# Recomputing w_x from x' in 17 steps of a 64-step scan, with the norm's rows spread by TensorE

**Profile.** How to read it: one execution, slowest core, us unless ns; L and a number is a source line. 1 busy time by engine, 2 the same in 40 slices (tenths; PEclk the granted TensorE clock), 3 DMA queues, 4 the chain that set the end, 5 groups by cost and what they waited for, 6 DMA issues and landing times.

```text
span 1549.2 us, 32885 instructions
## 1 busy us (share of the span) xinstructions
PE 1439.3 (93%) x6385; PEld 985.4 (64%) x6385; DVE 1354.0 (87%) x5717; ACT 1334.8 (86%) x2742; POOL 1131.6 (73%) x1053
## 2 busy tenths in 40 slices
PE   3999999999999999999999999999999999897570
PEld 2666666666666666666666666666666666575350
DVE  4899999999999999999999999999999987796473
ACT  3899999999999999999999999999999987596471
POOL 5777777777777777777777777777777773199875
PEclk9999999999999999999999999999999999999996
DMA  2354545555554455555545455666655544899999
GB/s 93 128 155 156 157 155 157 160 163 163 162 151 158 157 155 156 161 163 163 162 156 152 158 156 187 210 217 217 212 195 177 186 154 151 303 360 417 418 413 375
DMA packets 129324, 305.48 MB, mean 197 GB/s; under 512 B 21888, under 2 KB 22016, under 8 KB 129280
## 3 DMA queue, kind: packets, MB, share of 16 engines
q1 hardware_dynamic: 128560, 304.17, 59.2%
q10 hardware_dynamic: 720, 0.86, 0.2%
HBM read 203.75 MB, written 101.20 MB: 197 GB/s over the span
## 4 chain that ended last, share of the span: by engine, by line
PE 86%; DMA 5%; POOL 2%; issue 2%; ACT 1%; DVE 1%; SPq 0%; POOLq 0%; DVEq 0%; ACTq 0%
PE bank L392 28%; PE bank L371 11%; PE bank L376 10%; PE bank L378 10%; PE bank L377 9%; PE bank L383 7%; PE bank L442 7%; PE bank L473 4%; DMA out<-ahead 2%; DMA arena<-w_x 2%; DMA out<-arena 1%; POOL ahead L891 1%; ACT tail L802 1%; POOL rs_a L849 0%; DMA arena<-rs_rows 0%
## 5 line engine op out<-in xcount | busy, mean ns | idle before, releaser
L392 PE MATMUL bank<-arena,value_T 128*128 128x512 f32 x1024 | 481.4, 592 | 0.4 <-DVE arena L636 0.4
L860 POOL TENSOR_TENSOR arena<-arena,ln_rows 128x512 f32<-128x512 f32 x128 | 164.7, 1287 | 240.2 <-ACT arena L755 240.2
L505 DVE BATCH_NORM_STATS2 st<-arena 128x6 f32<-128x128 f32 x1536 | 317.2, 273 | 8.3 <-POOL arena L863 8.3
L376 PE MATMUL bank<-y_hi,key_lo 128*128 128x512 f32 x512 | 323.5, 632 | 0.0
L392 PEld LDWEIGHTS bank<-arena,value_T 128*128 128x128 f32 x1024 | 183.9, 190 | 134.2 <-issue 122.6
L371 PE MATMUL bank<-ident,arena 128*128 128x128 f32 x1536 | 232.8, 274 | 13.6 <-ACT arena L762 12.0
L755 ACT ACTIVATE arena<-arena,shift,rs_a 128x128 f32<-128x128 f32 x512 | 209.8, 482 | 21.2 <-DVE shift L567 19.1
L849 POOL TENSOR_TENSOR rs_a<-veps_a,neg_half 128x8 f32<-128x8 f32 x129 | 211.4, 1639 | 14.5 <-POOL veps_a L845 6.6
L876 POOL TENSOR_TENSOR rs_b<-veps_b,neg_half 128x8 f32<-128x8 f32 x130 | 214.2, 1648 | 10.3 <-POOL veps_b L868 0.2
L371 PEld LDWEIGHTS bank<-ident,arena 128*128 128x128 f32 x1536 | 187.8, 142 | 51.4 <-ACT arena L762 15.5
L762 ACT ACTIVATE arena<-arena,shift,rs_a 128x128 f32<-128x128 f32 x512 | 210.1, 483 | 4.4 <-DVE shift L581 4.4
(11 more groups left out here) (126 smaller groups left out, 2940.6 us busy)
## 6 DMA issues: line engine op xcount, KB each, us to landing
arena<-rs_rows SPq DMA_DIRECT2D x130, 512.0 KB, 4.9
arena<-in_x_t SPq DMA_DIRECT2D x128, 256.0 KB, 4.8
arena<-in_x_c SPq DMA_DIRECT2D x128, 256.0 KB, 5.2
x_prime<-arena SPq DMA_DIRECT2D x128, 256.0 KB, 2.1
w_x<-arena SPq DMA_DIRECT2D x128, 256.0 KB, 5.0
ahead<-x_prime SPq DMA_DIRECT2D x40, 512.0 KB, 7.0
out<-ahead SPq DMA_DIRECT2D x40, 512.0 KB, 7.3
ahead<-w_x SPq DMA_DIRECT2D x30, 512.0 KB, 10.0
```

What stands on the lines that cost most here:

```text
L376: pe.matmul(bank, lo, m_hi, start=True, stop=False)
L392: return pe.matmul(p_kv[:, :], value_T[:, j * C:(j + 1) * C], hid[j], start=(j == 0), stop=(j == HB - 1))
L505: s_ = dve.bn_stats(st[k][:, 6 * j:6 * j + 6], tile[:, j * C:(j + 1) * C])
```

**Starting point.**

| what | value |
|---|---|
| median of 3 runs | 1552.2 us (1551.92 to 1553.7) |
| profiled execution, own time | 1550.98 us |
| its span | 1549.2 us |
| PE busy | 1439.3 us (93%) |
| DVE busy | 1354.0 us (87%) |
| ACT busy | 1334.8 us (86%) |
| POOL busy | 1131.6 us (73%) |
| DMA, share of 16 engines (queue 1) | 59.2% |
| phase 1's split (fp32r) matmul of 512 columns, L377 | 393 ns mean, records overlap |

**Computes.**

```python
def _block(x, ...):                       # x: (4, 128, 128, 128), done for x and for x transposed
    t = _ln(t, ln0_g, ln0_b)
    y1 = _ln(t, ln1_g, ln1_b)
    t = t + einsum(sigmoid(y1) * y1, W_out)
    y2 = _ln(t, ln2_g, ln2_b)
    wht = y2 @ W_whiten.T
    k = square(relu(wht @ W_key.T))
    t = t + sigmoid(wht @ W_recep.T) * (k @ W_value.T)
...
x = x + block(ln_c(x))                    # layer 0: gives x'
t = tokens(x)                             # ffn on _ln_t(t)
Wx = _ln_t(t) @ W.T                       # w_x
Wx = batch_norm(Wx) * gamma + beta        # moments over all tokens
def step(yt, wx_t):                       # the scan over tokens
    yt = sigmoid(wx_t + yt @ V.T)
    return yt, yt
out = t + ys
```

**Patch.** 17 steps (19, 21, ..., 51, the list `REDO`) no longer load w_x. TensorE spreads the row of reciprocal deviations of such a step to 128 partitions in PSUM, four steps ahead: the rows are put into 50 partitions, with a high part in the lower and the remainder in the upper ones, and a matmul with a column of `row_pick` picks and sums two of them. VectorE multiplies x' by this, two steps ahead, into the slot's w_x half. In the step itself TensorE adds a second matmul to the bank, with the w_x matrix scaled by the batch norm (`wfs_T`), and ScalarE reads the bank directly; VectorE's addition is left out there. Four small loads, some casts and subtractions, a transpose and a matmul prepare the operands between the end of phase 1 and step 8. The tail loads count on the slots' semaphores in place of their own.

```diff
+    REDO = list(range(SLOTS + 1, L - WARM, 2))
...
+        row_pick = sb("row_pick", len(REDO), f32r, rows=SQ + len(REDO))
...
+        RP = SQ + len(REDO)
+        wf, diag, wfs_T = (value_T[:, k * C:(k + 1) * C] for k in range(3))
+        rse_rows = [ln0_rows[0:RP, t * N:(t + 1) * N] for t in range(TPS)]
+        rse_parts = [y2_hi[0:RP, :], y2_lo[0:RP, :]]
+        def rse_spread(i, g):
+            bank = banks[4 + 2 * (i % 2) + g * CH // N]
+            return bank[:, g * CH % N:g * CH % N + CH]
...
@@ block.sync
-                sp.dma_start(wx_step(s), columns(wx_d, s)).then_inc(tail_in[s - L + WARM], 16)
+                sp.dma_start(wx_step(s), columns(wx_d, s)).then_inc(wx_in[s % SLOTS], 16)
...
+            sp.wait_ge(rse_split, 1)
+            raw = rs_rows.rearrange("(n k c) -> n k c", k=2, c=N)[2 * REDO[0] + PAIR_B:2 * (REDO[-1] + 1) + PAIR_B, 1, :]
+            for t in range(TPS):
+                for at in (0, SQ):
+                    sp.dma_start(rse_rows[t][at:at + len(REDO), :],
+                                 raw.rearrange("(i t) c -> t i c", t=TPS)[t, 0:2 * len(REDO) - 1:2, :]).then_inc(rse_raw, 16)
...
-                if s + SLOTS < L - WARM:
+                if s + SLOTS < L - WARM and s + SLOTS not in REDO:
                     for g in range(G):
                         sp.wait_ge(z_mm[g], WARM + s + 1)
                     load_wx(s + SLOTS)
@@ block.tensor
+            def spread(i):
+                if i > 1:
+                    pe.wait_ge(redo_ok, G * (i - 1))
+                for g in range(G):
+                    at = g * CH % N
+                    mm = pe.matmul(rse_spread(i, g), row_pick[:, i:i + 1].to_broadcast([RP, C]), rse_parts[g * CH // N][:, at:at + CH],
+                                   start=True, stop=True)
+                mm.then_inc(redo_mm, 1)
             for s in range(L):
+                if s == 2:
+                    pe.transpose(banks[6][:, 0:C], wf_T[:, :], ident[:, :]).then_inc(wf_turned, 1)
+                if s == 6:
+                    pe.wait_ge(diag_ok, 2)
+                    pe.matmul(banks[7][:, 0:C], wf[:, :], diag[:, :], start=True, stop=True).then_inc(wfs_mm, 1)
...
                 for g in range(G):
                     pe.wait_ge(y_ok[g], WARM + s)
-                    v_y(g, group(wx_step(s - 1), g) if s else first_y[g])
+                    y = group(wx_step(s - 1), g) if s else first_y[g]
+                    if s in REDO:
+                        pe.wait_ge(redo_ok, G * REDO.index(s) + g + 1)
+                        pe.matmul(banks[g][:, 0:CH], wfs_T[:, :], group(wx_step(s), g), start=True, stop=False)
+                        pe.matmul(banks[g][:, 0:CH], V_T, y, start=False, stop=True).then_inc(z_mm[g], 1)
+                    else:
+                        v_y(g, y)
+                if s + 4 in REDO:
...
+                    spread(REDO.index(s + 4))
@@ block.vector
+            def scaled(i):
+                s = REDO[i]
+                dve.wait_ge(xp_in[s % SLOTS], 16 * (s // SLOTS + 1))
+                dve.wait_ge(added, TPS * (s - SLOTS + 1))
+                dve.wait_ge(redo_mm, i + 1)
+                for g in range(G):
+                    dve.tensor_tensor(group(wx_step(s), g), group(xp_step(s), g), rse_spread(i, g), ALU.mult).then_inc(redo_ok, 1)
...
             for s in range(L):
-                if s < L - WARM:
-                    dve.wait_ge(wx_in[s % SLOTS], 16 * (s // SLOTS + 1))
-                for g in range(G):
-                    argument(g, wx_step(s), WARM + s)
+                if s not in REDO:
+                    if s < L - WARM:
+                        loads[s % SLOTS] += 16
+                        dve.wait_ge(wx_in[s % SLOTS], loads[s % SLOTS])
+                    for g in range(G):
+                        argument(g, wx_step(s), WARM + s)
+                if s == 1:
+                    dve.wait_ge(rse_raw, 16 * 2 * TPS)
+                    for t in range(TPS):
+                        dve.tensor_copy(rse_parts[t], rse_rows[t]).then_inc(rse_cut, 1)
+                if s == 2:
+                    for t in range(TPS):
+                        dve.wait_ge(rse_cut, t + 1)
+                        dve.tensor_tensor(rse_parts[t][SQ:RP, :], rse_rows[t][SQ:RP, :], rse_parts[t][SQ:RP, :].bitcast(f32),
+                                          ALU.subtract).then_inc(rse_cut, 1)
...
+                if s + 2 in REDO:
+                    scaled(REDO.index(s + 2))
@@ block.scalar
             for s in range(L):
+                kept += s not in REDO
                 for g in range(G):
-                    state(g, group(wx_step(s), g), WARM + s)
+                    if s in REDO:
+                        act.wait_ge(z_mm[g], WARM + s)
+                        act.activation(group(wx_step(s), g), banks[g][:, 0:CH], ACT.Sigmoid, bias=bn_bias[:, 0:1]).then_inc(y_ok[g], 1)
+                    else:
+                        state(g, group(wx_step(s), g), WARM - 1 + kept)
@@ block.gpsimd
+            pool.memset(ln0_rows[:, :], 0.0).then_inc(rse_split, 1)
             pool.wait_ge(bn_dve, 6)
             pool.tensor_tensor(bn_small[:, 1:2], bn_small[:, 0:1], neg_half[:, 0:1], ALU.pow).then_inc(bn_pool, 1)
+            pool.tensor_tensor(row_pick[:, :], ident[0:RP, 0:len(REDO)], ident[0:RP, SQ:RP], ALU.add).then_inc(rse_split, 1)
```

More of the change, by code:

```diff
@@ L155, in metaformer_kernel @@
         late_diag_ok, late_row_mm, late_wx_ok = (sem(n) for n in ("late_diag_ok", "late_row_mm", "late_wx_ok"))
-        tail_in = sems("tail_in", WARM)
         wx_in, xp_in, out_done = sems("wx_in", SLOTS), sems("xp_in", SLOTS), sems("out_done", 4)
         z_mm, pre_ok, y_ok = sems("z_mm", G), sems("pre_ok", G), sems("y_ok", G)
+        rse_raw, rse_split, rse_cut, redo_mm, redo_ok = (sem(n) for n in ("rse_raw", "rse_split", "rse_cut", "redo_mm", "redo_ok"))
+        wf_turned, diag_ok, wfs_mm, wfs_ok = (sem(n) for n in ("wf_turned", "diag_ok", "wfs_mm", "wfs_ok"))
         added, compared, agreed, flag_mm, flag_part, flag_ok = (
@@ L240, in xp_step, with tail_due @@
             return slot(s)[:, NC:2 * NC]
+        RP = SQ + len(REDO)
[5 more added lines that the diff above has]
+            return bank[:, g * CH % N:g * CH % N + CH]
+        def tail_due(s):
+            return 32 if s % SLOTS < AHEAD else 16
         def group(ap, g):
@@ L479, in _ @@
                     v_y(g, warm_y[g])
-            for s in range(L):
+            def spread(i):
[6 more added lines that the diff above has]
+                mm.then_inc(redo_mm, 1)
+            for s in range(L):
+                if s == 2:
[3 more added lines that the diff above has]
+                    pe.matmul(banks[7][:, 0:C], wf[:, :], diag[:, :], start=True, stop=True).then_inc(wfs_mm, 1)
+                if s == REDO[0]:
+                    pe.wait_ge(wfs_ok, 1)
                 for g in range(G):
                     pe.wait_ge(y_ok[g], WARM + s)
-                    v_y(g, group(wx_step(s - 1), g) if s else first_y[g])
+                    y = group(wx_step(s - 1), g) if s else first_y[g]
[6 more added lines that the diff above has]
+                if s + 4 in REDO:
+                    if s + 4 == REDO[0]:
+                        pe.wait_ge(rse_split, 2)
+                        pe.wait_ge(rse_cut, 2 * TPS)
+                    spread(REDO.index(s + 4))
             pe.wait_ge(agreed, 1)
@@ L679, in _ @@
             for w in range(1, WARM):
-                dve.wait_ge(tail_in[w], 16)
+                dve.wait_ge(wx_in[(L - WARM + w) % SLOTS], tail_due(L - WARM + w))
                 for g in range(G):
                     argument(g, wx_step(L - WARM + w), w)
-            for s in range(L):
-                if s < L - WARM:
-                    dve.wait_ge(wx_in[s % SLOTS], 16 * (s // SLOTS + 1))
-                for g in range(G):
-                    argument(g, wx_step(s), WARM + s)
+            def scaled(i):
[5 more added lines that the diff above has]
+                    dve.tensor_tensor(group(wx_step(s), g), group(xp_step(s), g), rse_spread(i, g), ALU.mult).then_inc(redo_ok, 1)
@@ new lines, in _ @@
+            loads = [0] * SLOTS
+            for s in range(L - WARM, L):
+                loads[s % SLOTS] += 16
+            for s in range(L):
+                if s not in REDO:
+                    if s < L - WARM:
+                        loads[s % SLOTS] += 16
+                        dve.wait_ge(wx_in[s % SLOTS], loads[s % SLOTS])
[10 more added lines that the diff above has]
+                                          ALU.subtract).then_inc(rse_cut, 1)
+                if s == 3:
+                    dve.wait_ge(wf_turned, 1)
+                    dve.tensor_copy(wf[:, :], banks[6][:, 0:C]).then_inc(diag_ok, 1)
+                    dve.tensor_scalar(diag[:, :], ident[:, :], bn_scale[:, 0:1], None, ALU.mult).then_inc(diag_ok, 1)
+                if s == 8:
+                    dve.wait_ge(wfs_mm, 1)
```

(10 more changed lines are left out.)

**Predicted.** The prediction took the scan's DMA transfers as the limit: 1552.2 us, less 21.3 for dropped loads, plus 0.3 for loads of rows and 1.3 for near ties, gives 1532.5 us, 8 times in 10 between 1527 and 1545 us.

**Effect.** The kernel now needs 0.61% less time.

The changed kernel takes 1542.55 us (median of 5 runs, 1540.45 to 1544.22) against 1551.92 us (5 runs) for the kernel before. The ratio is 0.9939, with a 95% interval of 0.9927 to 0.9952: faster by about 9.4 us where 19.7 us were forecast. The profiled execution took 1542.79 us, with a span of 1541.0 us.

What follows compares the result with a forecast made beforehand.

Steps and rivals of the forecast that it cites:

- The transfers' term: In the scan: 17 of 42 loads of w_x removed, 8.9 MB at 418 GB/s, 21.3 us less.
- A pair of steps: In the scan: one plain and one changed step, with spreading, take 5.9 to 6.2 us of TensorE.
- VectorE's exchange of additions for products: In the scan: VectorE swaps four additions of 0.49 us for four products, which should be even.
- So the transfers stay the limit: In the scan: transfers end last, about 1525 us; GpSimd's adds end at 1518 us, TensorE within a few us.
- near ties: TensorE and GpSimd within a few us of the transfers, VectorE waiting for x' early: 1 to 2 us left.
- its 34 steps: In the scan: the 34 steps forming the plain-and-changed pairs end near 1495 us, before the last 12 steps.
- The term put at 1.3 us: Added in the sum for TensorE and GpSimd close to the transfers and VectorE's early waits for x'.
- The preparation: VectorE's preparation of operands costs some 4 us early in the scan, where the recurrence leads GpSimd.
- The way to the other side: Spreading, product and doubled matmul run serially: pair about 8 us, kernel about 1558 us; slower given 0.06.

**Why the prediction missed: GpSimd's adds and the comparison behind them became the end.**

The main cause of the measured outcome: 17 fewer loads free 20.5 us of transfers, but the recurrence (products, additions and sigmoids from step to step) got longer and held back GpSimd's adds of y to x'. Their last one ended at 1534.2 us, against 1517.0 us in the kernel before with only the loads left out, and the comparison on VectorE, held until that add had ended, closed the kernel at 1541.0 us. So some 10 to 11 us of the saving are lost again and 9.4 us are left (1551.9 to 1542.6 us). With the loads left out of the kernel before and nothing put in their place it took 1532.4 us; with the preparation and the comparison left out of the changed kernel it took 1533.3 us.

- **The transfers' term, 21.3 us less for 8.9 MB at 418 GB/s: right.** The loads alone measured 20.5 us less.
- **A pair of steps, one plain and one changed, at 5.9 to 6.2 us of TensorE: right.** It is 6.17 us in the chain of waits. With the second product left out a pair took 4.44 us, the last add ended at 1518.4 us and the kernel took 1533.7 us, so at 6.17 us TensorE does set the recurrence's pace.
- **VectorE's exchange of additions for products, held even: right, and a little better.** The product took 0.415 us, the addition 0.49 us.
- **The step that failed: "So the transfers stay the limit", with 1 to 2 us left for near ties.** It rests on GpSimd's adds taking 160 us in all, from 1357 to 1518 us, ahead of the last transfers at about 1525 us. That holds while the recurrence leads GpSimd: with the loads alone left out the adds ran without a gap and ended at 1517.0 us. In the changed kernel the recurrence needs 6.17 us for a pair and GpSimd's four adds about 5.0 us, so the lead of the recurrence was used up by about 1437 us, and from there GpSimd waited about 1.2 us in each pair. Its adds ran from 1359.6 to 1534.2 us, with 15.4 us between them in which GpSimd stood. The prediction's own figures, put together, would have said so: its 34 steps end near 1495 us, and 12 more steps at 2.5 us of GpSimd end near 1525 us (an estimate), level with the transfers and not 7 us ahead. The term put at 1.3 us measured about 10 us.
- **What follows the last add, priced at nothing.** The comparison had been in the trace before, from 1514.6 to 1524.6 us, under the stores. Now its first subtraction stood until 0.3 us after the last add, and from that add to the end of the span it was 6.8 us. With the comparison left out it was 4.1 us, for the last stores. So in the traces the comparison costs 2.7 us, with the preparation in the kernel (15.9 against 13.2 us from the last sigmoid) and without it (15.9 against 13.2 us again). The timed runs do not separate it: without it the kernel took 1541.3 us, and where the preparation was left out too, 1533.3 against 1536.5 us, the single runs overlap.
- **The preparation, priced at 4 us and held to be hidden early, where the recurrence leads GpSimd: wrong in size and in place.** Its two casts and two subtractions are 5.75 us of VectorE between steps. TensorE stood idle for 1.8 us and then for 3.1 us before the matmuls that follow, the granted clock fell from 1.00 to 0.54, the level of 1.2 GHz, and 16 records took 5.41 us, where the 80 behind them took 18.44 us, 3.7 us for 16. Without this work the kernel took 1536.5 us, 6.1 us less. It is far from the end in time, but TensorE has almost no gap after it in which to catch up (19.7 to 20 us busy in each 20 us up to 1510 us). What the Trainium skill says on the page "TensorE: Matmul & The Clock Gate" (What's actually happening), that the throttled state is the default and activity releases it, agrees with these rows: 1.00, then 0.54 and 0.60 after the idle stretch, then 1.00 again.
- **The two together.** Preparation and comparison are worth 8.9 us (1542.2 to 1533.3 us), and here the single runs lie clear of each other. It is not the transfers alone that end the kernel then: GpSimd's last add still ended 9.9 us later than with the loads alone left out, and the two kernels come to nearly the same time by different chains.
- **The steps themselves** would have ended near 1517 us by the prediction's figures; the last sigmoid ended at 1525.1 us. Of these 8 us the preparation is 5.6 us (1519.5 us without it), and a start 1.9 us later than in the kernel before most of the rest.
- **The way to the other side, a pair at 8 us and 1558 us: did not happen.** VectorE's scaling lay beside the products. The spreading did stand between them, with 0.66 us, and was in the pair's sum.

The time came to lie inside the stated range of 1527 to 1545 us, but not by the path that the prediction describes.

The start of the recurrence 1.9 us later (1335.4 against 1333.5 us) needs no cause in the change: in a second profile of the same changed kernel it stood at 1337.6 us, and in the kernel before without the 17 loads at 1334.8 us, so it moves by this much from run to run.

**What to carry to other kernels.**

When a load is bought off with work, the new end is the latest of all chains, not the old one minus the saving. Price each chain through to the end of the kernel, with the short serial work behind its last step that used to lie under stores. An engine that follows another one is not priced by its own busy time from its start: take the last step at which it is held back and add the work that it still has from there. Work put "early" into a chain that is to become the limit is paid in full, and a little more if the engine behind it falls idle.

**What the runs showed of the hardware.**

A VectorE subtraction, 128 x 256 with both inputs in SBUF, was held up until GpSimd's queue of adds, which read SBUF too, had run out. These are the four subtractions of the comparison (shortest, median and longest in ns), in the kernel before, in the kernel after, and in the kernel before without the 17 loads:

```profile
L693 DVE TENSOR_TENSOR ln_rows<-tail,zero_warm x4: 680/1480/1481, 1514.6 to 1518.0; 128x256 f32<-128x256 f32 x4
```

```profile
L776 DVE TENSOR_TENSOR ln_rows<-tail,zero_warm x4: 412/412/9248, 1525.2 to 1535.1; 128x256 f32<-128x256 f32 x4
```

```profile
L698 DVE TENSOR_TENSOR ln_rows<-tail,zero_warm x4: 410/412/20721, 1496.6 to 1517.9; 128x256 f32<-128x256 f32 x4
```

In the last two the long one is the first. It began while an add was running and ended at 1534.46 and at 1517.33 us, each time 0.3 us after GpSimd's last add, eight and 17 adds later; the other three took 0.41 us each. It ended 0.3 us after the last add also where the second product was left out (held 13.6 us) and where the preparation was (held 9.2 us). The adds lost nothing by it: 1.29 us each in the kernel after, and 1.29 us in the changed kernel without the comparison.

In the kernel before, GpSimd was as good as busy too (8.92 of 9 us from 1513 to 1522 us), but there the two engines took turns: one subtraction of 0.68 us and three of 1.48 us, beside adds that grew from 1.27 to 1.44 us. Between some of those adds the records leave 0.04 to 0.08 us, and in the other two kernels each begins before the one ahead has ended. Whether that decides who gets in, no run here tests. The 128 x 1024 product of the comparison took 2.17 us beside the adds in the kernel before, and 1.23 us after the last of them in the kernel after.

The new products, with one input in PSUM, took 0.415 us all through, beside a full GpSimd. This is what the Trainium skill states on the page "SBUF — State Buffer" (Who interferes with whom): a VectorE instruction with two SBUF inputs contends with a GpSimd instruction that reads SBUF, and one with a single SBUF input outside the 2-port modes does not. The traces agree. No run moved the comparison away from GpSimd's adds, so what that would give is open.
